# Late coarse angles and sines moved behind the first exponential, the table build reordered (S4D convolution with a LoRA feed-forward)

## What was changed

MIDDLE goes from 19 to 21, so ScalarE makes two more of the late coarse angles and GpSimd two fewer; GpSimd makes its share after the splits of head 2 and no longer ahead of them, and four of ScalarE's now stand behind the high parts of `t` of heads 0 and 1. VectorE's rounding of the late coarse angles goes to the end of step 2 (it was in steps 0 and 1), and the fine one is spread over the start and steps 0 and 1. ScalarE takes the fine sines at the end of step 1 and the coarse sines in step 3, between the exponential of head 1 and the turned z of head 1; they were in steps 0 and 1. A sine and an exponential need different tables, so the order sine, exponential, sine, exponential has two more table loads than sine, sine, exponential. The table products of heads 0 to 7 are built in two halves of four heads. `t` of head 0 is loaded by one transfer and no longer by two, and warm-up matmuls that use no result are cut (8 to 4, and 2 to none).

```diff
--- before.py
+++ after.py
@@ -18,14 +18,14 @@
 GH = P // COARSE
 G = H // GH
 BATCHES = ((0, 8), (8, H))
-MIDDLE = 19
+MIDDLE = 21
 ET, E, R = 16, 4, 8
 HALF = L // 2
 Z0, LG0 = HALF, HALF + E * R
 WIDE = L + E * R + E
 KB = HALF + E * R + E
 LORA_K = 3 * E * R + 2
-WARM_UP, FILL, EARLY = 8, 2, 10
+WARM_UP, EARLY = 4, 10
 FAR0 = 6
 KROW = P + L
 SCALING = 16.0 / 8.0
@@ -187,8 +187,7 @@
         k_done, k_ready = sem("k_done"), sem("k_ready")
         k_stored = [sem(f"k_stored{n}") for n in range(3)]
         coarse_ready, late_coarse_ready = sem("coarse_ready"), sem("late_coarse_ready")
-        first_block_loaded, first_block_hi, first_block_lo = (
-            sem("first_block_loaded"), sem("first_block_hi"), sem("first_block_lo"))
+        first_block_hi, first_block_lo = sem("first_block_hi"), sem("first_block_lo")
         pick_ready, picked, pick_used = sem("pick_ready"), sem("picked"), sem("pick_used")
         prior_ready, w_hi_ready, w_ready, mask_ready = (
             sem("prior_ready"), sem("w_hi_ready"), sem("w_ready"), sem("mask_ready"))
@@ -262,7 +261,6 @@
             sp.wait_ge(zeros_ready, 1)
             sp.dma_start(kpad[:, 0:P], zeros[:, :]).then_inc(zeros_stored, 16)
 
-            row = kpad[0:1, :]
             for g in range(2):
                 sp.wait_ge(k_ready, g + 1)
                 rows = kpad[g * GH:(g + 1) * GH, P:].rearrange("h (a b) -> h a b", b=FINE)
@@ -276,10 +274,7 @@
 
             sp.wait_ge(zeros_stored, 16)
             sp.wait_ge(k_stored[0], 16)
-            sp.dma_start(t_raw[:, 0, 0:P], bass.AP(row.tensor, row.offset + 1, [[1, P], [1, P]])).then_inc(
-                first_block_loaded, 16)
-            sp.dma_start(t_raw[:, 0, P:], bass.AP(row.tensor, row.offset + 1 + P, [[1, P], [1, L - P]])).then_inc(
-                t_loaded[0], 16)
+            load_t(0, 0)
             load_t(1, 1)
 
             def step(s, p, inner):
@@ -411,14 +406,13 @@
             pool.wait_ge(u_lo_ready, 1)
             split_u(1, 1)
             done = decays(*BATCHES[1], done, (4, 8, 16))
-            pool.wait_ge(t_lo_ready, 1)
-            coarse_turns(slice(MIDDLE, H), done).then_inc(late_coarse_ready, 1)
-            done += 1
             pool.wait_ge(t_lo_ready, 2)
 
             def split(h, p, inner):
                 split_u(h, p)
                 split_t(h, p)
+                if not inner and h == 2:
+                    coarse_turns(slice(MIDDLE, H), done).then_inc(late_coarse_ready, 1)
 
             steps(pool, split, 2, H)
 
@@ -470,15 +464,16 @@
             act.wait_ge(picked, 2)
             A.activation(lora_b[0:3 * E * R, :], pick_ps[0:3 * E * R, :], ACT.Copy, scale=SCALING).then_inc(lora_b_hi, 1)
             A.activation(lora_b[LORA_K - 2:LORA_K, :], b_raw[LORA_K - 2:LORA_K, :], ACT.Copy).then_inc(lora_b_hi, 1)
-            coarse_angles(BATCHES[1][0], MIDDLE - 4)
+            coarse_angles(BATCHES[1][0], MIDDLE - 6)
             act.wait_ge(picked, 3)
             A.activation(w_hi[:, :, L:], pick_a_ps, ACT.Copy).then_inc(w_hi_ready, 1)
-            coarse_angles(MIDDLE - 4, MIDDLE)
-            act.wait_ge(first_block_loaded, 16)
+            coarse_angles(MIDDLE - 6, MIDDLE - 4)
+            act.wait_ge(t_loaded[0], 16)
             A.activation(t_hi[:, 0, 0:P], t_raw[:, 0, 0:P], ACT.Copy).then_inc(first_block_hi, 1)
-            act.wait_ge(t_loaded[0], 16)
             A.activation(t_hi[:, 0, P:], t_raw[:, 0, P:], ACT.Copy).then_inc(t_hi_ready, 1)
+            coarse_angles(MIDDLE - 4, MIDDLE - 2)
             split_t(1, 1, 16)
+            coarse_angles(MIDDLE - 2, MIDDLE)
 
             def step(s, p, inner):
                 q = 1 - p
@@ -507,6 +502,8 @@
 
                 if behind:
                     split(s + 1)
+                if not inner and s == 3:
+                    coarse_sines(1)
 
                 def turned(h):
                     act.wait_ge(zt_done, h + 1)
@@ -521,10 +518,8 @@
                     if inner or s >= 2:
                         act.wait_ge(ffn_done, 2 * s - 2)
                     nc.scalar.activation(c_hi[:, p], conv_ps[:, p], ACT.Copy).then_inc(c_hi_ready, 1)
-                if not inner and s == 0:
+                if not inner and s == 1:
                     fine_sines(1)
-                if not inner and s == 1:
-                    coarse_sines(1)
 
             steps(act, step, 0, H + 2)
 
@@ -704,22 +699,30 @@
 
             after(t_p)
             dve.wait_ge(sin_ready, 1)
-            t_f = did(fine_rotate(hs))
+            front, back = slice(0, GH), slice(GH, 2 * GH)
+            dve.wait_ge(d_loaded, 16)
+            dve.wait_ge(len_loaded, 16)
+            t_f = did(fine_rotate(front))
             dve.wait_ge(sin_ready, 2)
             dve.wait_ge(amp_c_ready, 1)
-            coarse_side(hs).then_inc(table_ready, 1)
+            coarse_side(front).then_inc(table_ready, 1)
             after(t_f)
-            t_f = did(fine_join(hs))
+            t_f = did(fine_join(front))
             after(t_f)
-            fine_side(hs).then_inc(table_ready, 1)
-            dve.wait_ge(len_loaded, 16)
+            fine_side(front).then_inc(table_ready, 1)
+            t_f = did(fine_rotate(back))
+            coarse_side(back).then_inc(table_ready, 1)
+            after(t_f)
+            t_f = did(fine_join(back))
+            dve.wait_ge(k_done, 1)
+            V.tensor_tensor(k_sb[:, 0], first_k_ps[0], d_lag0[:, 0], ALU.add).then_inc(k_ready, 1)
+            after(t_f)
+            fine_side(back).then_inc(table_ready, 1)
             V.tensor_tensor(mask[:, :, :], len_i[:, :].rearrange("p (o b) -> p o b", o=1).broadcast_to([P, J, B]),
                             const[:, C_STEP:C_STEP + J].rearrange("p (j o) -> p j o", o=1).broadcast_to([P, J, B]),
                             ALU.is_gt).then_inc(mask_ready, 1)
-            dve.wait_ge(d_loaded, 16)
-            for g in range(2):
-                dve.wait_ge(k_done, g + 1)
-                V.tensor_tensor(k_sb[:, g], first_k_ps[g], d_lag0[:, g], ALU.add).then_inc(k_ready, 1)
+            dve.wait_ge(k_done, 2)
+            V.tensor_tensor(k_sb[:, 1], first_k_ps[1], d_lag0[:, 1], ALU.add).then_inc(k_ready, 1)
             dve.wait_ge(u_hi_ready, 1)
             V.tensor_tensor(u_lo[:, 0], u_raw[:, 0], u_hi[:, 0].bitcast(f32), ALU.subtract).then_inc(u_lo_ready, 1)
 
@@ -733,14 +736,10 @@
             dve.wait_ge(first_block_hi, 1)
             V.tensor_tensor(t_lo[:, 0, 0:P], t_raw[:, 0, 0:P], t_hi[:, 0, 0:P].bitcast(f32), ALU.subtract).then_inc(first_block_lo, 1)
             t_f = did(fine_turns(late))
-            after(t_f)
-            t_f = did(fine_offset(late))
-            after(t_f)
-            t_f = did(fine_whole(late))
             dve.wait_ge(t_hi_ready, 1)
             V.tensor_tensor(t_lo[:, 0, P:], t_raw[:, 0, P:], t_hi[:, 0, P:].bitcast(f32), ALU.subtract).then_inc(t_lo_ready, 1)
             after(t_f)
-            fine_rest(late).then_inc(ang_ready, 1)
+            table_step = [did(fine_offset(late))]
 
             dve.wait_ge(mask_ready, 1)
             dve.wait_ge(bias_ready, 1)
@@ -804,9 +803,11 @@
                     if not inner and s == 0:
                         dve.wait_ge(t_hi_ready, 2)
                         V.tensor_tensor(t_lo[:, 1], t_raw[:, 1], t_hi[:, 1].bitcast(f32), ALU.subtract).then_inc(t_lo_ready, 1)
+                        after(table_step[0])
+                        table_step[0] = did(fine_whole(late))
                     if not inner and s == 1:
                         after(table_step[0])
-                        coarse_rest(late).then_inc(ang_ready, 1)
+                        fine_rest(late).then_inc(ang_ready, 1)
                     if not inner and s == 2:
                         dve.wait_ge(sin_ready, 3)
                         table_step[0] = did(fine_rotate(late))
@@ -821,10 +822,12 @@
                         late_k_out()
                     dve.wait_ge(c_hi_ready, s + 1)
                     V.tensor_tensor(c_lo[:, p], conv_ps[:, p], c_hi[:, p].bitcast(f32), ALU.subtract).then_inc(c_lo_ready, 1)
-                if not inner and s == 0:
+                if not inner and s == 2:
                     dve.wait_ge(coarse_ready, MIDDLE)
                     dve.wait_ge(late_coarse_ready, 1)
-                    table_step[0] = did(coarse_whole(late))
+                    coarse_step = did(coarse_whole(late))
+                    after(coarse_step)
+                    coarse_rest(late).then_inc(ang_ready, 1)
                 if not inner and s == 1:
                     dve.wait_ge(lora_b_hi, 2)
                     lo_rows = slice(2 * E * R, 3 * E * R)
@@ -834,7 +837,6 @@
                     after(table_step[0])
                     table_step[0] = did(fine_join(late))
 
-            table_step = [0]
             steps(dve, step, 0, H + 3)
 
 
@@ -865,8 +867,8 @@
             pe.wait_ge(warm_ready, 1)
             warm_up(EARLY)
 
-            pe.wait_ge(table_ready, 2)
             for g in range(2):
```

(4 more changed lines are left out.)

## What the kernel has to compute

```python
def cond(u, length, log_dt, C, log_A_real, A_imag, D):      # u is x: (128, 32, 512)
    mask = (jnp.arange(Lq) < length[:, None]).astype(u.dtype)
    u_m = u * mask[:, None, :]
    # K = 2 Re sum_n Cs[h,n] exp(dtA[h,n] * l), 64 modes n, for each of 32 heads h
    kernel = _get_kernel(log_dt, C, log_A_real, A_imag, Lq)
    y = irfft(rfft(u_m, 2 * Lq) * rfft(kernel, 2 * Lq))[..., :Lq]
    y = y + u_m * D[:, None]
    return y * mask[:, None, :]

def ffn(x, W_base, b_base, lora_A, lora_B, router_W, router_b, domain_prior, active):
    y = jnp.einsum('bth,oh->bto', x, W_base) + b_base
    z = jnp.einsum('bth,erh->bter', x, lora_A[active])       # 4 experts of rank 8
    contribs = jnp.einsum('bter,eor->bteo', z, lora_B[active]) * 2.0
    logits = (jnp.einsum('bth,eh->bte', x, router_W) + router_b)[..., active]
    alpha = softmax(log(domain_prior[active] + 1e-12) + logits)
    return y + jnp.einsum('bteo,bte->bto', contribs, alpha)

out = x + ffn(cond(x, ...), ...)
```

## The kernel as it stood

| | us |
|---|---|
| median of 3 runs | 198.62 |
| lowest, highest | 198.56, 200.98 |
| profiled execution's own time | 198.56 |
| its span | 196.8 |

### One profiled run, no edit

One profiled execution on the slowest core, in us unless ns is written; L12 is line 12 of the kernel. 1 busy time (PEld: TensorE's weight loads), 2 busy tenths in 40 slices (PEclk: granted clock), 3 DMA queues, 4 the chain that ended last, 5 costly groups with the idle time before them and its releaser, 6 DMA issues.

```text
span 196.8 us, 4605 instructions
## 1 busy us (share of the span) xinstructions
PE 183.9 (93%) x1336; PEld 174.1 (88%) x1336; DVE 140.9 (72%) x417; ACT 98.4 (50%) x293; POOL 94.0 (48%) x97
## 2 busy tenths in 40 slices
PE   0499899899999999999999999999999999999992
PEld 0368789799999999999999999999999999999981
DVE  4999997877566766667777666676666666667753
ACT  2779467455436544444445555445545544444330
POOL 5549474955244544555555555444444444555000
PEclk9999999999999999999999999999999999999999
DMA  3810484484288767675666566666666665643332
GB/s 112 308 82 14 151 263 114 127 258 153 68 270 281 242 193 218 179 219 170 219 189 199 187 213 205 194 190 202 213 213 213 207 208 184 217 145 107 108 110 107
DMA packets 21093, 35.68 MB, mean 181 GB/s; under 512 B 3498, under 2 KB 4554, under 8 KB 20956
## 3 DMA queue, kind: packets, MB, share of 16 engines
q1 hardware_dynamic: 21084, 35.57, 57.9%
HBM read 27.09 MB, written 8.47 MB: 181 GB/s over the span
## 4 chain that ended last, share of the span: by engine, by line
PE 76%; DVE 17%; ACT 2%; issue 2%; DMA 1%; DVEq 0%
PE ffn_ps L931 45%; PE conv_ps L917 23%; PE ffn_ps L950 4%; DVE w_lo L730 2%; PE zt_ps L941 2%; PE pick_ps L912 2%; DVE conv_ps L802 1%; DVE ang_c L594 1%; DMA modes<-modes_in 1%; DVE o_sb L762 1%; DVE ex_q L564 1%; ACT L498 1%; DVE sin_f L691 1%; DVE sin_f L688 1%; ACT c_hi L523 1%
## 5 line engine op out<-in xcount | busy, mean ns | idle before, releaser
L931 PE MATMUL ffn_ps<-w_hi,c_hi 128*128 128x256 f32 (+1 forms) x256 | 78.4, 306 | 0.7 <-DVE o_sb L762 0.7
L387 POOL TENSOR_TENSOR u_split<-u_raw,u_split 128x512 fp32r<-128x512 f32 x31 | 41.0, 1322 | 75.2 <-ACT u_split L440 75.2
L931 PE MATMUL ffn_ps<-w_hi,c_lo 128*128 128x256 f32 (+1 forms) x256 | 74.0, 289 | 0.0
L931 PE MATMUL ffn_ps<-w_lo,c_hi 128*128 128x256 f32 (+1 forms) x256 | 73.8, 288 | 0.0
L931 PEld LDWEIGHTS ffn_ps<-w_hi,c_hi 128*128 128x128 f32 x256 | 48.1, 188 | 1.2 <-issue 1.0
L931 PEld LDWEIGHTS ffn_ps<-w_lo,c_hi 128*128 128x128 f32 x256 | 48.4, 189 | 0.0
L931 PEld LDWEIGHTS ffn_ps<-w_hi,c_lo 128*128 128x128 f32 x256 | 48.2, 188 | 0.0
L823 DVE TENSOR_TENSOR c_lo<-conv_ps,c_hi 128x512 fp32r<-128x512 f32 x32 | 22.1, 691 | 29.4 <-ACT c_hi L523 29.4
L391 POOL TENSOR_TENSOR t_lo<-t_raw,t_hi 128x512 fp32r<-128x512 f32 x30 | 40.0, 1335 | 0.6 <-ACT t_hi L444 0.6
L917 PE MATMUL conv_ps<-u_split,t_hi 128*128 128x512 f32 (+2 forms) x196 | 38.9, 335 | 0.0
L917 PEld LDWEIGHTS conv_ps<-u_split,t_hi 128*128 128x128 f32 x196 | 31.8, 189 | 2.8
(11 more groups left out here) (140 smaller groups left out, 205.9 us busy)
## 6 DMA issues: line engine op xcount, KB each, us to landing
u_raw<-u_in SPq DMA_DIRECT2D x32, 256.0 KB, 3.4
x_sb<-x_in SPq DMA_DIRECT2D x32, 256.0 KB, 3.0
t_raw<-kpad SPq DMA_DIRECT2D x31, 256.0 KB, 3.7
out<-o_sb SPq DMA_DIRECT2D x31, 256.0 KB, 2.1
w_raw<-wt_in SPq DMA_DIRECT2D x1, 1024.0 KB, 5.5
lb<-lb_in SPq DMA_DIRECT2D x1, 256.0 KB
la<-la_in SPq DMA_DIRECT2D x1, 256.0 KB
out<-o_sb SPq DMA_DIRECT2D x2, 128.0 KB, 1.8
```

What stands on the lines that cost most here:

```text
L387: P_.tensor_tensor(u_lo[:, p], u_raw[:, p], u_hi[:, p].bitcast(f32), ALU.subtract).then_inc(u_lo_ready, 1)
L931: mm = nc.tensor.matmul(ffn_ps[:, p, bank, 0:cols.stop - cols.start], cc[:, p, j * P:(j + 1) * P], w[:, j, cols], start=(n == 0 and j == 0 ...
```

## On the chip

Run time went up by 2.5%.

The changed kernel takes 203.51 us (median of 4 runs, 202.78 to 205.36), the kernel before 198.63 us. The ratio is 1.0249, with an interval of 1.0203 to 1.0294. The forecast was 199.6 us, with a range up to 200.8.

The account below looks back on a forecast made before the run. The prediction took the vector queue to bound the kernel up to step 3, the matrix engine from there. Hand-over 0.1, late experts' product 0.8 and step 4's 0.1 sum to 1.0 us on 198.62: 199.6 us, range 198.2 to 200.8.

Parts of the forecast that it names:

- hand-over: Residual of head 0 releasing the second weight product, 37.92 us before; forecast to move by -0.4 to +0.6 us, likeliest +0.1.
- the early start: At the front, the first products start up to about 1 us sooner, turning into a matrix engine wait for the residual.
- the same work ahead of the residual: VectorE's queue up to the residual of head 0: unchanged work, plus the overhead of four more small instructions.
- an earlier first exponential: Ahead of the residual of head 0: the first exponential comes earlier, with about as much work then standing behind it.
- strongest way to a faster kernel: Moved rounding's subtraction takes about half as long in its new place, hand-over 1.5 us sooner, kernel at 198.0 us.
- The terms for the two additional table switches: Step 3: experts' product 0.7 to 0.9 us late, counted as 0.8; step 4: VectorE delayed, 0.1 us allowed.

## Looking back

### Why the prediction was wrong

The main cause of the slowdown is a wait. The matrix engine stood idle for 3.4 us in step 3 (36.25 to 39.66 us) until VectorE had added the residual of head 0, where before it waited 0.27 us, and this wait costs twice: everything behind it starts 1.74 us later, and the idle engine's clock falls to 1.2 GHz. With the coarse work of the late heads alone put back where it was, and its two table loads gone with that, the wait was 0.2 us and the kernel took 199.93 us, against 203.51.

The step that failed is the time of that hand-over. The forecast put it between 0.4 us earlier and 0.6 us later, likeliest 0.1 us later; it came 1.74 us later. It was right that the early start would turn into a wait, and that the vector queue has the same work ahead of the residual. It also balanced an earlier first exponential against about as much more work behind it, and this is where the sum fails. The exponential came 1.75 us earlier (29.73 against 31.48 us), but from there to the end of the residual it took 9.79 us instead of 6.30, 3.49 us more, of which the moved rounding is 2.84 and a slower join 0.57. Seen from the first convolution, it missed how the same work would run:

- The vector queue is not full at the front any more: from 20 to 24 us VectorE is busy for 2.97 us where it was for 3.93. It waits 0.49 us for the high part of `t` of head 0 and 0.54 us for the first convolution, and 1.61 us of fine rounding that used to run ahead of that convolution's mask now follow behind it. The mask itself comes 1.14 us earlier than before (23.31 against 24.45 us), which does not pay for them.
- The three table instructions ahead of the residual run beside GpSimd's splits of `u` and `t`. By the chains of the two kernels the first step of the coarse rounding takes 0.99 us (0.55 before, with GpSimd idle), its subtraction 1.85 (1.72 before) and the join of the fine sines 1.61 (1.04 before), together 1.14 us more. The join alone, moved to where GpSimd is idle, took 0.55 us. Why it took 1.04 us in the kernel before, also beside a split, and 1.61 here, no run shows.

From the mask of head 0 to the end of its residual VectorE needs 16.21 us where it needed 13.33. That is 2.88 us more: the fine rounding's 1.61, these 1.14 and 0.13 of small differences. Less the 1.14 us of the earlier mask it gives the 1.74.

The forecast's strongest way to a faster kernel was that the subtraction might run at half its time in its new place. Half of 1.72 us is 0.9 of the 1.5 us that it counted for this. The instruction can run so fast: with the coarse work put back it took 0.94 us, with GpSimd idle beside it. But its place in the changed kernel is as crowded as the old one.

The Trainium skill, on the page "SBUF — State Buffer", section "Who interferes with whom", says that a vector instruction with two inputs in SBUF contends with a GpSimd instruction that reads SBUF. The join adds two halves of a tile in SBUF while GpSimd's splits read SBUF, and this case's traces agree, with 1.61 us beside them against 0.55 without.

The second miss is that no term stood for the clock. In the changed kernel it was at 0.50 from about 38.5 to 45.4 us, and twelve matmuls took 3.26 us where they took 1.85. From the hand-over to the convolution of head 4 the matrix engine took 6.18 us (39.66 to 45.84) where it took 3.73 (37.92 to 41.65). With 14 matmuls of no use in the gap the clock stayed at 1.00 there, and the time from the residual to the end fell from 161.5 us to 160.2, and to 160.1 with idle spots near 14 us filled as well; it was 159.0 in the kernel before. That gives the account of the profiled run, 4.2 us longer: 1.7 us for the late residual, about 1.1 for what stays when the clock is full, chiefly the experts' input z, which ScalarE now turns later (0.7 to 0.8 us of waiting), and about 1.4 for the clock. The median run lies 0.7 us above the profiled one, and the mean clock of the runs tells why: 0.983 at 202.78 and 203.08 us, 0.975 at 203.94, 0.966 at 205.36. With both the gap and the idle spots near 14 us filled, all four runs were at 1.00 and within 0.4 us of each other, at 202.06 us. About 0.9 us of that is delay by the filling itself, by which the residual ends later.

The Trainium skill's page "TensorE: Matmul & The Clock Gate", section "What's actually happening", has the clock at two levels only, and says that the number of slow matmuls at the start of one kernel differs from run to run. The traces agree on the levels: the stretches read 0.50 or 1.00 but where a change falls into them. What differs from run to run here is the mean clock of a whole run, 0.966 to 0.983, with 202.78 to 205.36 us.

The terms for the two additional table switches were of the right size. A sine put at that place in the kernel before, with both its loads, took it from 198.55 to 199.44 us, against the 0.9 us (0.8 and 0.1) of the forecast. In the profiled run of the changed kernel the turned z of head 1 was ready at 43.44 us, 0.6 us too late for a matrix engine at full clock (39.66 + 3.14 = 42.80 us by the old pace), but the slowed engine asked for it at 45.05. So the two losses overlap, and filling the gap wins back less (1.3 to 1.4 us) than the 6.18 - 3.73 = 2.45 us by which the slow stretch was longer.

Two points stay open. With the coarse work back in place, the rest of the change still cost 1.4 us (199.93 against 198.55 us). That trace has a 0.9 us wait for z of head 0, behind two sines ahead of its exponential, but it is of a run whose clock fell early, and no run took the parts of the front apart. And this early fall, seen in three of the profiled kernels that keep the new front (from 15.5 to 18.3 us, 3.5 us of delay in one of them), was not prevented in every run by filling the idle spots of up to 0.8 us ahead of it: one run in four was still at a mean clock of 0.975. Whether the warm-up matmuls that the change cut there bring it on, no run shows.

### What to carry to other kernels

Where one engine's queue runs full up to a hand-over, moving its work behind an earlier milestone of another engine brings nothing: add up the queue up to the hand-over, and add its new idle spots and the neighbours that slow it. A tight chain that lets the matrix engine finish early and then wait can be worse than one that keeps it evenly late, because, as here, the wait can also cost clock behind it. When a change makes the runs of a steady kernel spread by 1%, look at the granted clock of each run first.

### What the runs showed that was not expected

- With one vector instruction moved behind the residual the gap was 2.0 us, and the clock fell too: the mean clock of the profiled run was 0.991, against 0.983 with the gap of 3.4 us. In the kernel before, whose longest wait behind 12 us was 0.56 us, the clock stayed at 1.00.
- The clock fell well after the idle time had begun, or when it was over: near 38.5 us in the gap that began at 36.25, near 38.9 us when the gap of 2.0 us had ended at 38.19, and near 15.5 us when the idle spots near 13 to 15 us had passed and the engine was full again.
- After a table load the function starts at once, and the load behind the last instruction: an ACTIVATE ends at 41.07 us, the load runs from 41.08 for 1.28 us, the sine starts at 42.38.
- The same 128x768 subtraction on VectorE took 0.94 us with GpSimd idle and 1.80 and 1.92 us beside its splits.
